# Two PSUM copies of each layer step go to VectorE, modulation columns are computed later, and the merge order is new

## The edit

- In each layer step the copy of the turned q (`qkT`, 0) and that of the even heads' turned exponentials (`PT`, par 0) go from ScalarE to VectorE; the semaphore of the `PT` copies becomes two.
- Modulation columns 2 to 5 are no longer computed ahead of row 1's first transposes, but into spare columns of row 1's first bank of key sums (`Z`); VectorE copies them out there and works out the gates after it. The load of their weights goes behind those of WK and WQ.
- The layer norm's `var + EPS` is no operation of its own: ScalarE's logarithm takes EPS as its bias, and the first step of the root's refinement adds it. VectorE is left with three small operations for the root.
- The rotary table is loaded once; GpSimd derives both layers' tables from that copy.
- The merge orders of all five engines are new.

```diff
...
         def small(name, *shape):
             return [sb(f"{name}{b}", [P, *shape]) for b in range(B)]
-        bn, mv, var, lnv, y0, rt = small("bn", NT, 6), small("mv", NT, 2), small("var", NT), small("lnv", 2 * LH), small("y0", 2 * LH), small("rt", NT)
+        tiny = sb("tiny", [P, 1])
+        bn, mv, lnv, y0, rt = small("bn", NT, 6), small("mv", NT, 2), small("lnv", 2 * LH), small("y0", 2 * LH), small("rt", NT)
         rs, rn = small("rs", 2, 2 * LH), small("rn", NT)
...
                 return (s_fkT if t[2] else s_fqT), l * NT + t[1] + 1
-            if kind in ("S", "PT", "O"):
-                return {"S": s_fexp, "PT": s_fpt, "O": s_on}[kind], 2 * (l * NT + t[1]) + t[2] + 1
+            if kind == "PT":
+                return (s_fpt1 if t[2] else s_fpt0), l * NT + t[1] + 1
+            if kind in ("S", "O"):
+                return {"S": s_fexp, "O": s_on}[kind], 2 * (l * NT + t[1]) + t[2] + 1
             if kind == "OT":
...
             *((WQKV[:, l, :], wqkv[l]) for l in range(DEPTH)),
-            *((ROT[:, l, :, :, :], rot_d) for l in range(DEPTH)),
+            (ROT[:, DEPTH - 1, :, :, :], rot_d),
             (scl[:, 0, :, :], qsc.partition_broadcast(P)), (scl[:, 1, :, :], ksc.partition_broadcast(P)),
...
             sp.dma_start(WV, wv).then_inc(s_load_v, 16)
-            sp.dma_start(wm[:, 2 * D:], wmod[:, 2 * D:]).then_inc(s_load_rest, 16)
             sp.dma_start(WK, wk).then_inc(s_load_k, 16)
             sp.dma_start(WQ, wq).then_inc(s_load_q, 16)
+            sp.dma_start(wm[:, 2 * D:], wmod[:, 2 * D:]).then_inc(s_load_rest, 16)
             for loads, done in ((load_gate, s_load_gate), (load_out, s_load_out)):
...
         def _(pe):
             mm = nc.tensor.matmul
-            def modulation(b, parts):
+            def modulation(tile, parts):
                 for j in parts:
-                    last = mm(bank[ROW_BANKS * b + 3][:, j * B:(j + 1) * B], wm[:, j * D:(j + 1) * D], sil[:, :], start=True, stop=True)
-                last.then_inc(s_modps, 1)
+                    last = mm(tile[:, j * B:(j + 1) * B], wm[:, j * D:(j + 1) * D], sil[:, :], start=True, stop=True)
+                return last
             def a_norm(b):
-                if b == 1:
-                    yield
-                    pe.wait_ge(s_load_rest, 16)
-                    modulation(1, range(2, 6))
                 for t in range(NT):
...
                 tile = a_begin(b, "Z", g)
+                if g == 0 and b == 1:
+                    pe.wait_ge(s_load_rest, 16)
+                    modulation(tile[:, 2 * DK:], range(2, 6))
                 for m in range(GS):
...
             def f_read(b, l, i, par):
                 yield
-                pe.wait_ge(*s_fpt.of(b, 2 * (l * NT + i) + par + 1))
+                pe.wait_ge(*(s_fpt1 if par else s_fpt0).of(b, l * NT + i + 1))
                 pe.wait_ge(*s_fv.of(b, l * NT + i + 1))
...
             pe.wait_ge(s_sil, 1)
-            modulation(0, range(2))
+            modulation(bank[3], range(2)).then_inc(s_modps, 1)
             def row(b):
...
                 dve.wait_ge(*s_bn.of(b, base + 2 * n))
-                v.tensor_scalar(var[b][:, 0:n], mv[b][:, 0:n, 1], EPS, None, ALU.add).then_inc(s_var[b], 1)
-                yield
                 dve.wait_ge(*s_y0.of(b, 2 * call + 2))
-                v.scalar_tensor_tensor(out=rt[b][:, 0:n], in0=var[b][:, 0:n], scalar=-0.5, in1=yl[b][:, 0:n],
+                v.scalar_tensor_tensor(out=rt[b][:, 0:n], in0=mv[b][:, 0:n, 1], scalar=EPS, in1=yl[b][:, 0:n],
+                                       op0=ALU.add, op1=ALU.mult).then_inc(s_rn[b], 1)
+                yield
+                dve.wait_ge(*s_rn.of(b, 3 * call + 1))
+                v.scalar_tensor_tensor(out=rt[b][:, 0:n], in0=rt[b][:, 0:n], scalar=-0.5, in1=yl[b][:, 0:n],
                                        op0=ALU.mult, op1=ALU.mult).then_inc(s_rn[b], 1)
-                yield
-                dve.wait_ge(*s_rn.of(b, 3 * call + 1))
-                v.tensor_tensor(rt[b][:, 0:n], rt[b][:, 0:n], yl[b][:, 0:n], ALU.mult).then_inc(s_rn[b], 1)
                 yield
...
                 dve.wait_ge(*a_tile(b, "Z", g))
+                if g == 0 and b == 1:
+                    link(v.tensor_copy(raw[:, :], a_bank(b, "Z", g)[:, 2 * DK + 2 * B:2 * DK + 6 * B]))
                 zb = a_bank(b, "Z", g)[:, 0:2 * DK].rearrange("p (a d) -> p a d", a=2)
...
                 dve.wait_ge(s_keep, 1)
+                dve.wait_ge(s_mod, 1)
                 yield from layer_norm(b, lambda t: X[b][:, t, :], fe, s_fn, 1)
...
                                        in1=rs[b][:, j % 2, par:LH:2], op0=ALU.mult, op1=ALU.mult).then_inc(s_nb[b], 1)
+            def f_turn(b, l, t):
+                yield
+                dve.wait_ge(*f_tile(b, "qkT", l, t, 0))
+                if l + t == 0:
+
+                    dve.wait_ge(*s_zero.of(b, 1))
+                v.tensor_copy(FQT[b][:, :, t * P:(t + 1) * P], f_bank(b, "qkT", l, t, 0)[:, :].rearrange("p (a t) -> p a t", a=HP))\
+                    .then_inc(s_fqT[b], 1)
+
+            def f_open(b, l, i):
+                yield
+                dve.wait_ge(*f_tile(b, "PT", l, i, 0))
+                v.tensor_copy(PTf[b][:, 0, :, :], f_bank(b, "PT", l, i, 0)[:, :].rearrange("p (h s) -> p h s", h=4)).then_inc(s_fpt0[b], 1)
+
             def f_read(b, l, i, par):
...
             finish(a_norm(1))
-            dve.wait_ge(s_modps, 2)
-            link(v.tensor_copy(raw[:, :], bank[ROW_BANKS + 3][:, 2 * B:6 * B]))
             finish(a_modulate(1))
             def gate():
...
             def modulation():
+                yield
                 for j in range(2, 6):
...
                         link(v.tensor_tensor(gab[:, :], src, gab[:, :], ALU.max))
-                        link(v.tensor_tensor(MOD[:, :, j], gab[:, :], gsg[:, :], ALU.mult))
+                        last = v.tensor_tensor(MOD[:, :, j], gab[:, :], gsg[:, :], ALU.mult)
+                        if j == 2:
+                            link(last)
+                last.then_inc(s_mod, 1)
             def keep():
                 yield
-                modulation()
                 dve.wait_ge(s_setup_act, 3)
...
                 yield from f_norm(b)
+                yield from f_turn(b, 0, 0)
                 yield from f_modulate(b)
...
                     for i in range(NT):
+                        if l + i:
+                            yield from f_turn(b, l, i)
                         for par in range(2):
                             yield from f_softmax(b, l, i, par)
+                        yield from f_open(b, l, i)
                         for par in range(2):
...
                     yield from keep()
+                else:
+                    yield from modulation()
                 for n in range(0, NSEG, GS):
...
             def a_gate(b, hf):
...
                     yield
+                    act.wait_ge(s_mod, 1)
                     act.wait_ge(*a_tile(b, "y", hf, 1))
...
             def inverse_root(b, call):
                 yield
-                act.wait_ge(*s_var.of(b, call + 1))
-                n = 2 if call in (1, 2) else NT
-                f(lnl[b][:, 0:n], var[b][:, 0:n], ACT.Ln).then_inc(s_y0[b], 1)
+                n, base = 2 if call in (1, 2) else NT, (0, 8, 12, 16, 24)[call]
+                act.wait_ge(*s_bn.of(b, base + 2 * n))
+                f(lnl[b][:, 0:n], mv[b][:, 0:n, 1], ACT.Ln, bias=tiny[:, 0:1]).then_inc(s_y0[b], 1)
                 yield
...
             def f_turn(b, l, t):
-                yield
-                act.wait_ge(*f_tile(b, "qkT", l, t, 0))
-                if l + t == 0:
-
-                    act.wait_ge(*s_zero.of(b, 1))
-                copy(FQT[b][:, :, t * P:(t + 1) * P], f_bank(b, "qkT", l, t, 0)[:, :].rearrange("p (a t) -> p a t", a=HP))\
-                    .then_inc(s_fqT[b], 1)
                 yield
...
                 last.then_inc(s_fexp[b], 1)
-            def f_open(b, l, i, par):
-                yield
-                act.wait_ge(*f_tile(b, "PT", l, i, par))
-                copy(PTf[b][:, par, :, :], f_bank(b, "PT", l, i, par)[:, :].rearrange("p (h s) -> p h s", h=4)).then_inc(s_fpt[b], 1)
+            def f_open(b, l, i):
+                yield
+                act.wait_ge(*f_tile(b, "PT", l, i, 1))
+                copy(PTf[b][:, 1, :, :], f_bank(b, "PT", l, i, 1)[:, :].rearrange("p (h s) -> p h s", h=4)).then_inc(s_fpt1[b], 1)
             def f_rows(b, l, i):
...
             f(sil[:, :], cT[:, :], ACT.Exp, scale=-1.0).then_inc(s_setup_act, 1)
+            act.wait_ge(s_tiny, 1)
             for b in range(B):
...
                         yield from f_exp(b, l, i, 1)
-                        yield from f_open(b, l, i, 0)
-                        yield from f_open(b, l, i, 1)
+                        yield from f_open(b, l, i)
                     yield from f_rows(b, l, NT - 1)
...
                         yield
```

(48 more changed lines are left out.)

## The program it belongs to

```python
mod = (silu(c) @ wmod).reshape(B, 6, 1, D)          # six columns of modulation per row
sa, ca, ga, sb, cb, gb = (mod[:, j] for j in range(6))
ga = (2 * (ga >= 0) - 1) * max(abs(ga), 0.25)       # gb likewise
h = layernorm(x) * (1 + ca) + sa
x = x + ga * attention_with_memory(h)               # 8 segments of 64 tokens, 16 heads, memory and z carried
h = layernorm(x) * (1 + cb) + sb
x = x + gb * two_layers(h)                          # below, twice
# one layer: h = shift(x); q, k, v = h @ wqkv; q, k = l2norm * scale, rotary
#   x += local_attention(q, k, v, window 64) @ wo
#   h = layernorm(shift(x)) * lg + lb;  a, g = split(h @ w1 + b1);  x += (a * gelu(g)) @ w2 + b2
```

## Baseline

| | |
|---|---|
| time, median of 3 runs | 425.34 us (422.84 to 433.65) |
| profiled execution, span of its slowest core | 428.0 us (all cores 413.0 to 428.0) |
| busy: TensorE, VectorE, ScalarE, GpSimd | 79%, 61%, 55%, 38% |
| mean granted TensorE clock of that core | 0.951 |
| HBM read, written | 16.44 MB, 5.24 MB |

### Profiler output for the unedited kernel

One profiled execution on the slowest core, in us unless ns is written; L12 is line 12 of the kernel. 1 busy time (PEld: TensorE's weight loads), 2 busy tenths in 40 slices (PEclk: granted clock), 3 DMA queues, 4 the chain that ended last, 5 costly groups with the idle time before them and its releaser, 6 DMA issues.

```text
span 428.0 us, 12820 instructions; the slowest of 8 cores (413.0 to 428.0 us)
## 1 busy us (share of the span) xinstructions
PE 340.1 (79%) x5256; PEld 232.2 (54%) x5256; DVE 260.2 (61%) x543; ACT 235.1 (55%) x495; POOL 161.4 (38%) x200
## 2 busy tenths in 40 slices
PE   2695798966989997786977888795988788878794
PEld 1474676765777866544644555441433455655343
DVE  4248364655285889877797534646275757434754
ACT  1174477834556764355467975633375759675230
POOL 0000501333384767827766442202526664540000
PEclk9999599989899999979999999998699989989999
DMA  6827354186433350110111110000100102100001
GB/s 171 208 96 165 91 161 116 36 163 206 110 100 114 68 159 9 50 28 2 26 25 26 29 39 2 14 0 0 25 3 7 44 2 51 39 2 15 0 0 51
DMA packets 33273, 26.24 MB, mean 61 GB/s; under 512 B 21184, under 2 KB 28736, under 8 KB 33088
## 3 DMA queue, kind: packets, MB, share of 16 engines
q1 hardware_dynamic: 33216, 25.42, 23.3%
HBM read 16.44 MB, written 5.24 MB: 51 GB/s over the span
## 4 chain that ended last, share of the span: by engine, by line
PE 52%; ACT 17%; DVE 11%; issue 10%; DMA 6%; SPq 2%; POOL 1%; DVEq 0%; ACTq 0%; POOLq 0%
ACT rowmem L1444 15%; PE banks L808 7%; PE banks L606 5%; PE banks L862 4%; PE banks L900 4%; PE banks L753 4%; PE banks L880 3%; PE banks L619 3%; DMA rowmem<-in_wmod 2%; PE banks L838 2%; PE banks L850 2%; DMA rowmem<-v_d 2%; PE banks L910 2%; PE banks L818 2%; PE banks L730 2%
## 5 line engine op out<-in xcount | busy, mean ns | idle before, releaser
L1444 ACT ACTIVATE rowmem<-banks 128x512 f32<-128x512 f32 x226 | 135.5, 635 | 116.1 <-PE banks L808 35.7
L808 PE MATMUL banks<-WQKV,rowmem 128*128 128x512 f32 x88 | 49.8, 662 | 12.5 <-ACT rowmem L1444 6.3
L1444 ACT ACTIVATE rowmem<-banks,nb,rs 128x128 f32<-128x128 f32 x128 | 48.3, 480 | 10.4 <-DVE nb L1241 10.4
L606 PE MATMUL banks<-rowmem,early 128*64 128x64 f32 x1024 | 37.6, 233 | 3.8 <-issue 3.6
L1718 POOL TENSOR_TENSOR rowmem<-rowmem 128x512 f32<-128x512 f32 x14 | 18.6, 1327 | 57.4 <-DVE rowmem L1127 48.0
L1749 POOL TENSOR_TENSOR rowmem<-rowmem,ROT 128x1024 f32<-128x1024 f32 x16 | 37.7, 2356 | 6.4 <-DVE rowmem L1228 6.4
L1698 POOL TENSOR_TENSOR rowmem<-rowmem,KEEP 128x512 f32<-128x512 f32 x16 | 20.9, 1315 | 50.3 <-DVE KEEP L1374 41.8
L1444 ACT ACTIVATE rowmem<-rowmem 128x512 f32<-128x512 f32 x61 | 36.5, 626 | 5.2 <-DVE rowmem L1102 3.0
L606 PEld LDWEIGHTS banks<-rowmem,early 128*64 128x64 f32 x1024 | 34.3, 146 | 9.4 <-issue 8.6
L560 POOL TENSOR_TENSOR rowmem<-early 128x512 f32<-128x512 f32 x16 | 20.3, 1269 | 45.8 <-DVE early L1206 45.8
L1236 DVE TENSOR_REDUCE fmax<-banks 128x4 f32<-128x512 f32 x32 | 21.9, 686 | 21.0 <-PE banks L838 20.8
(11 more groups left out here) (133 smaller groups left out, 635.8 us busy)
## 6 DMA issues: line engine op xcount, KB each, us to landing
v_d<-rowmem SPq DMA_DIRECT2D x8, 512.0 KB, 3.7
rowmem<-v_d SPq DMA_DIRECT2D x32, 128.0 KB, 3.8
rowmem<-rowmem SPq DMA_DIRECT2D x28, 130.0 KB, 2.3
rowmem<-gz_d SPq DMA_DIRECT2D x28, 128.0 KB, 3.3
WQKV<-in_wqkv SPq DMA_DIRECT2D x2, 768.0 KB, 6.6
early<-in_wout SPq DMA_DIRECT2D x2, 512.0 KB, 11.9
ROT<-in_rot_d SPq DMA_DIRECT2D x2, 512.0 KB, 6.6
W<-in_w SPq DMA_DIRECT2D x1, 682.0 KB, 7.5
```

The lines of the kernel that those rows point to most:

```text
L606: last = mm(tile[half_rows(a), cl * 64:(cl + 1) * 64], weights[:, ch * DK:(ch + 1) * DK], hT[b][:, g * NPG:(g + 1) * NPG, a, :].rearrange( ...
L808: mm(tile[:, :], RS[b][:, t * P:(t + 1) * P], WQKV[:, l, w * INNER:(w + 1) * INNER], start=True, stop=True).then_inc(f_ready[b], 1)
L1444: return nc.scalar.activation(o, i, func, **kw)
```

## Measured

Change in run time: -4.0%.

The kernel after took 408.98 us (median of 5 runs, 404.48 to 420.15) against 424.88 us for the kernel before; the ratio is 0.9604 with a 95% interval of 0.9523 to 0.9684, so it is 4% faster.

The account below looks back on a forecast made before the run. It took the start as bound by TensorE's fixed order and weight waits, the layers by TensorE, held mostly by ScalarE. Sum: 425.3 - 2.5 - 5 - 1 = 417 us, range 409 to 424 us.

Parts of the forecast that it names:

- The first value projection begins 2 to 3 us earlier: Kernel start, TensorE: moving the modulation columns lets row 0's projection, begun at 15.94 us, start earlier; counted as 2.5 us.
- A copy takes about 0.7 us on VectorE: Layers: 32 PSUM copies add 22 us to VectorE, which idles 21.0 us before the score maxima alone.
- a third of the 15.1 us that TensorE waits for ScalarE: Layers: of TensorE's waits, 8.9 us before value products and 6.2 us before the exponentials' transposes, 5 us is gained.
- The strongest way to the slower side: Layers: copies 0.4 us late on VectorE, half showing, lose 6 us; about 428 us; slower by over 2%: chance 0.06.
- About 1 us from the missing variance operation: Three late norms per row: dropping one short link in each gives about 1 us.
- nothing visible from the single table load: Rotary table: loading it once instead of twice was given no visible gain.

## Review

### Why the prediction was wrong in its size, and what carried the gain

The kernel got 4% faster, 424.88 to 408.98 us, where 417 us in a range of 409 to 424 us was forecast: the way was right, but the gain of 15.9 us was nearly twice the forecast one of 8.3 us. **The main cause is that the moved operations pay, but, as placed here, only in the new merge orders.** The numbers are those of the median core at an undisturbed clock, as medians over 4 to 20 executions of each kernel. The whole change took it from 417.2 to 399.7 us. The new orders with the old operations gave 417.4 us, no gain. The new operations in the old orders gave 423.0 us, no gain either. With everything new except that the 32 copies stood on ScalarE again it took 412.4 us, so the copies bring 12.7 us there; with only the modulation columns early again it took 402.8 us, so their lateness brings 3.1 us. That leaves 1.9 of the 17.7 us that all operations together bring in the new orders, if the parts add up, which was not shown.

- *The first value projection begins 2 to 3 us earlier because the modulation columns are moved.* The size was about right: 14.1 us before, 11.0 us after, on the median core. The reason was one of two, and either is enough. The projection began at about 11.2 us with only the operations new and likewise with only the orders new; TensorE's new order puts row 1's transposes, and the columns with them, behind row 0's first projection. The earlier start by itself did not show in the time: neither of these kernels was faster than before. The term's value of 2.5 us against the 3.1 us measured for late columns is therefore partly luck.
- *A copy takes about 0.7 us on VectorE, in time in which VectorE is idle.* Right: 683 and 689 ns, and the idle time before the score maxima fell from 21.0 to 8.5 us.
- *Moving the copies gains a third of the 15.1 us that TensorE waits for ScalarE, 5 us.* This is the step that failed. In the new orders the copies on VectorE are worth 12.7 us (12.9 us in the time of the layers, 223.2 us with them on ScalarE and 210.3 us on VectorE), and in the old orders nothing (222.1 us before, 222.5 us with the new operations). There is no single number for such a move. In the old orders VectorE reached the turned exponentials late: TensorE waited 9.6 us for the copy before the value products, and VectorE waited 2.1 us for the tile. In the new orders those numbers are 1.9 and 8.8 us. The Trainium skill says under "PSUM — Partial Sum Buffer", "Engine vs sequencer instructions", that the queues of VectorE and ScalarE are strictly first in, first out; the traces agree, with a copy in the old orders whose tile was complete at 242.15 us and which began at 243.46 us, behind a rotation of 1.22 us.
- *The strongest way to the slower side: copies that stand behind longer operations of VectorE, about 428 us.* It was there in the old orders, where the one undisturbed execution took 429.19 us, and the waits above show it. That these late copies account for the missing gain is read from the waits; no kernel with the copies at other places in the old orders was run, and as the orders of all engines were exchanged together, the share of VectorE's own order is not separated.
- *The new merge orders had no term in the sum.* This was the larger omission, since they decide whether the other terms come in at all. In the attention, where no copy was moved, the profiled executions end 9.1 us earlier, 189.3 instead of 198.4 us. The new orders alone showed 2.5 us of that and the late columns 2.2 us, and the copies nothing (189.2 us with them back on ScalarE); with a spread between cores of 9 to 12 us these parts are rough. The remaining 4.4 us stay open: the variance operations and the second table load are among what is left for them. The new operations in the old orders left the end of the attention at 198.4 us.
- *Waits are counted, the clock is not.* The sum took only TensorE's waits. Averaged over the cores of the profiled executions, TensorE's own busy time, with the same 5256 matmuls, fell from 340.4 to 329.9 us, half of the 20.2 us by which the mean span fell. It goes with the granted clock: 39.7 us per core at half clock before, 20.9 us after. With the 32 copies back on ScalarE the busy time was 334.2 us on the undisturbed cores, so about 4 of the 13 us that the copies bring are returned inside matmuls and not in waits.
- *About 1 us from the missing variance operation, nothing visible from the single table load.* Neither was measured by itself; the 1.9 us that are left over above would have to hold both.

### What to carry to other kernels

Where every engine runs a fixed order, an operation moved to a less busy engine can be worth nothing until the orders have that engine free for it when its input comes. Compare both sides of the handover: how long the reader waits for the operation, and how long the operation's engine waits for the input. Judge such a change with its order, and undo the two separately: here neither alone shortened the kernel, and both together took 17.5 us off the median core. Compare over several executions, too: a single pair of profiles put this gain at 20.9 us and credited the orders alone with 3.8 us that other executions do not bear out. Fewer waits of TensorE also returned time inside its matmuls here, with the granted clock, so a sum over waits alone came out too small.

### What the runs showed of the hardware

TensorE's clock fell after its waits and stayed low for a while after work had resumed. In the kernel before, slowest core, it idled 4.58 us for the values to come back from memory, to 40.45 us. The granted clock was 1.00 up to 41.1 us and 0.50 from there to 51.3 us, which makes 0.82 in the window from 25 to 50 us. The same 32 matmuls took 1.15 us ahead of the wait and 1.96 us after it (timeline, TensorE only):

```profile
34.13 1.15 PE L606 MATMUL banks<-rowmem,early 128*64 128x64 f32 x32 [0.19 <-DVE rowmem L1119]
...
40.45 0.69 PE L730 MATMUL banks<-rowmem 64*64 64x64 f32 x32 [4.58 <-DMA rowmem<-v_d]
41.08 1.96 PE L606 MATMUL banks<-rowmem,early 128*64 128x64 f32 x32
```

The busy time of each engine in the first two windows, before and after (start and end us; length; PE, PEld, DVE, ACT and POOL busy; granted clock, DMA share, GB/s):

```profile
0.00:25.00 25.00, 12.49 (x118) 8.89 (x120) 8.93 (x42) 7.05 (x14) 0.44 (x8) 1.00 0.70 184
25.00:50.00 25.00, 17.82 (x410) 14.82 (x408) 14.12 (x27) 13.10 (x22) 2.17 (x2) 0.82 0.51 128
```

```profile
0.00:25.00 25.00, 16.04 (x206) 11.14 (x208) 10.81 (x43) 10.48 (x20) 0.47 (x9) 1.00 0.65 184
25.00:50.00 25.00, 18.91 (x519) 15.50 (x515) 16.59 (x23) 16.03 (x26) 2.52 (x2) 1.00 0.74 165
```

In the kernel after that wait is gone, the clock stays at 1.00 in both windows, and TensorE gets through 519 matmuls instead of 410 in the second. The new orders removed the wait. On the eight cores of before it took 1.9 to 4.9 us; with the new operations in the old orders it is still 1.9 to 4.0 us on seven cores; with the old operations in the new orders, variance early, and in the kernel after no core has it.

The low level in the half clock column is half of 2.4 GHz, 1.2 GHz. An estimate of what it cost: 18.8 us less at half clock (39.7 less 20.9), times 0.41 (1 less 1.15 over 1.96), is 7.8 us of the 10.4 us by which TensorE's busy time fell. Single cores bear it out: 327.4 us busy with 13.7 us at half clock (core 5 of after), 342.4 us busy with 47.8 us at half clock (core 4 of before), or 0.44 us per us. The Trainium skill, "TensorE: Matmul & The Clock Gate", "What's actually happening", has a gate that passes all or half of a 2.4 GHz clock's pulses by how busy TensorE has been lately; for this wait the trace agrees, with the two times of the same 32 matmuls on either side of the 4.58 us.
